# Mixture of experts: chosen rows scattered to expert regions and computed in 72 blocks, in place of every expert on every row

**Profiler page.** One profiled execution on the slowest core, in us unless ns is written; L12 is line 12 of the kernel. 1 busy time (PEld: TensorE's weight loads), 2 busy tenths in 40 slices (PEclk: granted clock), 3 DMA queues, 4 the chain that ended last, 5 costly groups with the idle time before them and its releaser, 6 DMA issues. The chain is left out here.

```text
span 11347.1 us, 139191 instructions
## 1 busy us (share of the span) xinstructions
PE 8812.6 (78%) x45074; PEld 5500.2 (48%) x45281; DVE 5923.2 (52%) x8912; ACT 5463.1 (48%) x9730; POOL 3397.9 (30%) x2514
## 2 busy tenths in 40 slices
PE   5578888888899850577777777777777769999999
PEld 4422222222377640455555555555555546666666
DVE  2266666666322123577777777777777752222222
ACT  1124444444511210577777676776777753333333
POOL 7611001111044025344444444444444420000000
PEclk6579999999866985788888888888888889999999
DMA  2221222211100222000000000000000000000000
GB/s 87 56 36 25 35 32 35 35 31 25 19 23 7 67 63 79 1 5 5 5 5 5 5 5 5 5 5 5 5 5 5 3 20 10 7 9 7 8 8 8
DMA packets 211249, 227.32 MB, mean 20 GB/s; under 512 B 29193, under 2 KB 163505, under 8 KB 210248
## 3 DMA queue, kind: packets, MB, share of 16 engines
q1 hardware_dynamic: 182008, 169.50, 7.0%
q0 software_dynamic: 28672, 50.72, 1.6%
HBM read 139.32 MB, written 88.87 MB: 20 GB/s over the span
## 5 line engine op out<-in xcount | busy, mean ns | idle before, releaser
L1855 ACT ACTIVATE m_weighed<-m_stage,m_ct 128x256 f32<-128x256 f32 x3584 | 1452.9, 470 | 790.0 <-PE m_stage L2116 782.1
L593 ACT ACTIVATE a_pt<-a_score 128x1024 f32<-128x1024 f32 x1024 | 1036.3, 1023 | 1333.5 <-PE a_score L770 1330.2
L2010 DVE TENSOR_TENSOR_SCAN m_hb<-m_da,m_u 128x1024 f32<-128x1024 f32 x640 | 1463.2, 2286 | 195.6 <-PE m_stage L2116 178.1
L656 DVE TENSOR_REDUCE a_tops<-a_work 128x1 f32<-128x512 f32 x2048 | 1279.5, 683 | 431.2 <-PE a_work L743 415.6
L2131 PE MATMUL m_y<-g_ident,m_weighed 128*128 128x128 f32 x7168 | 1143.2, 291 | 337.1 <-ACT m_weighed L1855 336.8
L2116 PE MATMUL m_stage<-g_ident,m_hb 128*128 128x128 f32 x7168 | 1181.9, 302 | 216.6 <-ACT m_weighed L1855 168.1
L1986 DVE TENSOR_TENSOR m_u<-m_work,m_dtx 128x1024 f32<-128x1024 f32 x896 | 1103.0, 1231 | 462.5 <-PE m_work L2144 339.4
L1874 ACT ACTIVATE m_da<-m_dt,m_decay 128x511 f32<-128x511 f32 (+2 forms) x2048 | 1188.4, 660 | 88.7 <-POOL m_dtx L1701 88.7
L2131 PEld LDWEIGHTS m_y<-g_ident,m_weighed 128*128 128x128 f32 x7168 | 906.5, 151 | 633.6 <-ACT m_weighed L1855 403.5
L2116 PEld LDWEIGHTS m_stage<-g_ident,m_hb 128*128 128x128 f32 x7168 | 937.1, 156 | 428.9 <-ACT m_weighed L1855 328.2
L2386 DVE SCALAR_TENSOR_TENSOR t_h<-t_down,t_comb,t_h 128x128 f32<-128x128 f32 x1024 | 288.3, 344 | 1573.0 <-PE t_down L2442 1573.0
(11 more groups left out here) (291 smaller groups left out, 12037.3 us busy)
## 6 DMA issues: line engine op xcount, KB each, us to landing
part_rows<-a_parts SPq DMA_DIRECT2D x32, 768.0 KB, 4.1
a_qs<-part_rows SPq DMA_DIRECT2D x96, 256.0 KB, 8.8
a_ks<-part_rows SPq DMA_DIRECT2D x96, 256.0 KB, 8.7
slots_x<-e_zeros SPq DMA_DIRECT2D x20, 512.0 KB, 4.8
x_rows<-slots_x SPq DMA_DIRECT2D x16, 640.0 KB
slots_y<-x_outs SPq DMA_DIRECT2D x16, 640.0 KB, 4.5
first_layer_out<-g_h SPq DMA_DIRECT2D x16, 512.0 KB, 3.3
m_hl<-first_layer_out SPq DMA_DIRECT2D x16, 512.0 KB, 4.0
```

Source lines behind the costliest of these rows:

```text
L593: nc.scalar.activation(pt[:, s % RING, :], score[s % 2][:], ACT.Exp, scale=HD ** -0.5).then_inc(s_exp, 1)
L656: ins = nc.vector.tensor_reduce(tops[:, c, col:col + 1], work[:, cols], AX_X, ALU.max)
L1855: ins = nc.scalar.activation(weighed[:, i, cut], stage[bank][:, cut], ACT.Copy, scale=ct[s][:, (t0 + t) // P, q:q + 1])
L2010: ins = nc.vector.tensor_tensor_scan(hb[:, r, d, :], da[:, DA_AT[u], d, :], ups[:], 0.0, ALU.mult, ALU.add)
```

**Starting point.**

- median of 3 runs: 11,359.76 us (11,353.56 to 11,377.07)
- profiled execution, its span: 11,348.86 us, 11,347.1 us
- PE, DVE, ACT, POOL busy: 78%, 52%, 48%, 30%
- mixture-of-experts stage: from between 9,215 and 9,300 us to the end
- its up and down matmuls (L2432, L2442): 971.1 us + 955.8 us of PE
- first layer's combine, first to last gather: 4,154.1 to 4,472.7 us
- first layer's route, first to last scatter: 3,099.5 to 3,704.8 us

**Task.**

```python
def _L1_ffn_ref(x, Wg, bg, W1, b1, W2, b2):   # H 128, FF 512, E 8, K 2
    logits = x @ Wg + bg
    w, idx = jax.lax.top_k(logits, K)
    w = jax.nn.softmax(w, axis=-1)
    h = jax.nn.silu(jnp.einsum('bsh,ehf->ebsf', x, W1) + b1[:, None, None, :])
    y = jnp.einsum('ebsf,efh->ebsh', h, W2) + b2[:, None, None, :]
    comb = jnp.einsum('bske,bsk->ebs', jax.nn.one_hot(idx, E, dtype=x.dtype), w)
    return jnp.einsum('ebsh,ebs->bsh', y, comb)
...
    h = h + _L1_ffn_ref(_layernorm(h, axis=-1), L1_ffn_Wg, L1_ffn_bg, ...)
```

**Modification.**

`moe_phase` is replaced by three phases. `moe_route_phase` takes 16 steps of 1,024 rows: norm, router, choice of two, running counts, and 16 indirect scatters of 128 rows into one region per expert of a DRAM tensor; at the end it makes tables of 72 blocks (row and expert of each) and the place of each row's outputs, and zeroes 512 rows behind each region. `moe_blocks_phase` walks over the 72 blocks of 512 rows, with rows and a pack of weights (128 x 1,156 float32) loaded for each from DRAM by the tables. `combine_phase`, now used twice, gathers two rows for each row, 256 indirect gathers in all, and adds them by weight. Small blocks of code clear semaphores ahead of four phases.

```diff
@@ combine_phase and a new helper
+def clear(nc, semaphores):
+    with nc.Block() as block:
+        @block.sync
+        def _(sp):
+            for one in semaphores:
+                sp.sem_clear(one)
-def combine_phase(nc, g, slots_y, h_out):
+def combine_phase(nc, g, slots_y, h_out, name, stats):
...
+        clear(nc, made + s_rows)
...
-                    nc.vector.bn_stats(g.stat[:, bass.ds(tile, 1), :], g.h[:, bass.ds(tile, 1), :])
+                    if stats:
+                        nc.vector.bn_stats(g.stat[:, bass.ds(tile, 1), :], g.h[:, bass.ds(tile, 1), :])
@@ moe_phase goes, these come
+RT = 8
+STEPS = TILES // RT
+ROOM = TOK + CW
+NBLK = TOK * K2 // CW + E2
...
+def moe_route_phase(nc, g, h_in, rows_x, w):
...
+        @block.sync
+        def _(sp):
...
+            sp.wait_ge(s_const, 1)
+            for e in range(E2):
+                sp.dma_start(chunk(rows_x, E2 * ROOM + e * CW), zeros[:]).then_inc(s_zero, 16)
+            sp.wait_ge(s_tab, 1)
+            for e in range(E2):
+                row = sp.value_load(tail[0:1, e:e + 1], min_val=0, max_val=E2 * ROOM - CW)
+                sp.dma_start(chunk(rows_x, row), zeros[:]).then_inc(s_zero, 16)
+            sp.wait_ge(s_zero, 2 * E2 * 16)
...
+            def scatter(c, k):
+                pool.wait_ge(s_slots, c + 1)
+                pool.sem_inc(s_pool, 1)
+                for j in range(RT):
+                    for n in range(K2):
+                        nc.gpsimd.indirect_dma_start(
+                            rows_x, bass.IndirectOffsetOnAxis(ap=slots[:, k, n, j:j + 1], axis=0), xn[:, k, j, :], None,
+                            bounds_check=E2 * ROOM - 1, oob_is_err=False).then_inc(s_scat[k], 16)
...
+            def norm(c, k, reused):
+                dve.wait_ge(s_h[k], (c - k) * 8 + 16)
+                if reused:
+                    dve.wait_ge(s_scat[k], (c - k) * (SCATTERS // 2))
+                    dve.wait_ge(s_turn, c - 1)
+                for j in range(RT):
+                    tile = c * RT + j
+                    ins = nc.vector.tensor_scalar(xn[:, k, j, :], g.h[:, bass.ds(tile, 1), :].rearrange("p o d -> p (o d)"),
+                                                  g.mean[:, bass.ds(tile, 1)], g.rstd[:, bass.ds(tile, 1)],
+                                                  ALU.subtract, ALU.mult)
+                ins.then_inc(s_xn, 1)
...
+            def step(c, k, seen_, more):
+                choose(c)
+                prefix(c)
+                if more:
+                    norm(c + 1, 1 - k, seen_ > 0)
+                slot(c, k, seen_ > 1)
...
+def moe_blocks_phase(nc, g, rows_x, rows_y, pack):
...
+            def load(n, k):
+                row = sp.value_load(g.block_row[0:1, bass.ds(n, 1)], min_val=0, max_val=LAST_ROW)
+                sp.dma_start(rows[:, k], chunk(rows_x, row)).then_inc(s_in[k], 16)
+
+            def store(n, k):
+                sp.wait_ge(s_o, n + 1)
+                sp.dma_start(chunk(rows_y, n * CW), outs[:, k]).then_inc(s_out[k], 16)
+
+            def weights(n, k):
+                e = sp.value_load(g.block_expert[0:1, bass.ds(n, 1)], min_val=0, max_val=E2 - 1)
+                sp.dma_start(cur[:, k, :], pack[:, bass.ds(e, 1), :].rearrange("p o c -> p (o c)")).then_inc(s_w[k], 16)
...
+            with sp.Fori(0, PAIRS - 1) as i:
+                for k in range(2):
+                    sp.wait_ge(s_turn, i * 2 + (k + 1))
+                    load(i * 2 + (k + 2), k)
+                    sp.wait_ge(s_down, i * 2 + (k + 1))
+                    sp.sem_inc(s_go, 1)
+                    weights(i * 2 + (k + 2), k)
+                    sp.sem_inc(s_go, 1)
+                    store(i * 2 + k, k)
...
+            def step(n, k, seen_, more):
+                pe.wait_ge(s_w[k], (n - k) * 8 + 16)
+                pe.wait_ge(s_xt, n + 1)
+                for f in range(FT):
+                    if seen_:
+                        pe.wait_ge(s_act, (n - 1) * FT + (f + 1))
+                    nc.tensor.matmul(ups[f][:], cur[:, k, f * P:(f + 1) * P], xt[:, k, :], start=True,
+                                     stop=True).then_inc(s_up, 1)
+                if more:
+                    turn(n + 1, 1 - k, True)
+                if seen_ > 1:
+                    pe.wait_ge(s_o, n - 1)
+                pe.wait_ge(s_act, n * FT + FT)
                 for j in range(CH):
+                    o = down[k][:, j * P:(j + 1) * P]
                     for f in range(FT):
+                        nc.tensor.matmul(o, hid[:, f, j * P:(j + 1) * P],
+                                         cur[:, k, OFF_DOWN + f * DM:OFF_DOWN + (f + 1) * DM], start=(f == 0), stop=False)
+                    ins = nc.tensor.matmul(o, ones[:], cur[0:1, k, OFF_OUT:OFF_OUT + DM], start=False, stop=True)
                 ins.then_inc(s_down, 1)
@@ lm_tower
-            combine_phase(nc, g, slots_y, first_out)
+            combine_phase(nc, g, slots_y, first_out, "c", True)
...
-        moe_phase(nc, g, mixed_out, out, {k[4:]: v for k, v in a.items() if k.startswith("moe_")})
+        setup_moe(nc, ctx, g)
+        moe_route_phase(nc, g, mixed_out, rows_x, {"wg": a["moe_wg"], "bg": a["moe_bg"], "upto": a["upto"],
+                                                   "iota": a["moe_iota"]})
+        moe_blocks_phase(nc, g, rows_x, rows_y, a["moe_pack"])
+        combine_phase(nc, g, rows_y, out, "o", False)
```

More of the change, by code:

```diff
@@ L84, in embed_phase @@
         s_cols = sem("id_columns_ready")
-        s_rows = [sem(f"rows_gathered{i}") for i in range(SLOTS)]
+        s_rows = [nc.alloc_semaphore(f"e_rows_gathered{i}") for i in range(SLOTS)]
         s_masked = sem("rows_masked")
@@ L898, in route_phase @@
         s_slots = sem("slots_ready")
-        s_scat = [sem(f"rows_scattered{i}") for i in range(RING)]
+        s_scat = [nc.alloc_semaphore(f"r_rows_scattered{i}") for i in range(RING)]
         s_up = sem("up_done")
@@ L1327, in combine_phase @@
         s_cols = sem("slot_columns_ready")
-        s_rows = [sem(f"rows_gathered{i}") for i in range(SLOTS)]
+        s_rows = [nc.alloc_semaphore(f"{name}_rows_gathered{i}") for i in range(SLOTS)]
         s_step = sem("vector_steps")
@@ L2205 @@
 E2, K2 = 8, 2
-def moe_phase(nc, g, h_in, out, w):
-    with ExitStack() as ctx:
-        sb = lambda name, shape, dt=F32: ctx.enter_context(nc.sbuf_tensor("t_" + name, shape, dt))
-        ps = lambda name, shape, dt=F32: ctx.enter_context(nc.psum_tensor("t_" + name, shape, dt))
-        sem = lambda name: ctx.enter_context(nc.semaphore("t_" + name))
+RT = 8
+STEPS = TILES // RT
+ROOM = TOK + CW
+NBLK = TOK * K2 // CW + E2
+OFF_DOWN = FF
+OFF_BIAS = FF + FT * DM
+OFF_OUT = OFF_BIAS + FT
+PACK = OFF_OUT + DM
@@ new lines, in setup_moe @@
+def setup_moe(nc, ctx, g):
+    sb = lambda name, shape, dt=F32: ctx.enter_context(nc.sbuf_tensor("g_" + name, shape, dt))
+    g.h = sb("h_moe", [P, TILES, DM])
+    g.gate = sb("gate_moe", [P, TILES, K2])
+    g.slot = sb("slot_moe", [P, TILES, K2], U32)
+    g.block_row = sb("block_row", [P, NBLK], I32)
+    g.block_expert = sb("block_expert", [P, NBLK], I32)
+def moe_route_phase(nc, g, h_in, rows_x, w):
+    with ExitStack() as ctx:
+        sb = lambda name, shape, dt=F32: ctx.enter_context(nc.sbuf_tensor("s_" + name, shape, dt))
+        ps = lambda name, shape, dt=F32: ctx.enter_context(nc.psum_tensor("s_" + name, shape, dt))
+        made = []
+        sem = lambda name: made.append(ctx.enter_context(nc.semaphore("s_" + name))) or made[-1]
+        RW = RT * P
@@ L2227, in moe_phase @@
[L2227 to L2232, removed]
+        tri_f = sb("tri_f", [P, P])
+        iota = sb("iota", [P, NBLK])
+        tri = sb("tri", [P, P], BF16)
+        ones = sb("ones", [P, P], BF16)
+        zeros = sb("zeros", [P, CH, DM])
+        order = sb("order", [P, RT, E2])
+        resume = sb("resume", [P, E2, RT])
@@ new lines, in moe_route_phase @@
+        xn = sb("xn", [P, 2, RT, DM])
+        xt = sb("xt", [P, RW])
+        lg = sb("lg", [P, RT, E2])
+        hot = sb("hot", [P, K2, RT, E2])
+        both = sb("both", [P, E2, RT], BF16)
+        cum = sb("cum", [P, E2, RT])
+        before = sb("before", [P, E2, RT])
+        before_b = sb("before_b", [P, E2, RT], BF16)
+        seen = sb("seen", [P, E2])
+        seen_b = sb("seen_b", [P, E2], BF16)
+        rank = sb("rank", [P, K2, TILES])
+        top = sb("top", [P, K2, RT])
+        flag = sb("flag", [P, E2, RT])
@@ new lines, in moe_route_phase @@
+        place = sb("place", [P, K2, TILES])
+        base = sb("base", [P, E2])
+        mine = sb("mine", [P, K2, TILES])
+        slot_f = sb("slot_f", [P, K2, RT])
+        slots = sb("slots", [P, 2, K2, RT], U32)
+        mix = sb("mix", [P, TILES])
+        grown = sb("grown", [P, TILES])
+        total = sb("total", [P, E2])
+        steps512 = sb("steps512", [P, NBLK])
+        over = sb("over", [P, E2, TOK // CW])
+        blocks = sb("blocks", [P, E2])
+        upto = sb("upto", [P, E2])
@@ L2233, in moe_phase @@
```

(282 more changed lines are left out.)

142 lines of the change are left out of this document (102 added, 40 removed).

**Outcome.** Change in run time: -4.7%.

The changed kernel takes 10,832.07 us (median of 4 runs, 10,826.4 to 10,835.0) against 11,356.83 us, a ratio of 0.9534 with a 95% interval of 0.9517 to 0.955: 525 us or 4.7% faster. The profiled execution took 10,835.0 us, its span is 10,833.2 us at a mean granted clock of 0.82.

The account below looks back on a forecast made before the run. TensorE, 96% busy, was taken to bound the old stage; 742 + 476 + 340 + 25 = 1,583 us would replace 2,080, about 500 us less. Predicted 10,860 us, 8 times in 10 between 10,770 and 10,970 us.

Parts of the forecast that it names:

- everything lies on the path: Whole stage: about 2,080 us is removed, and all that comes counts in full because the three new phases follow one another.
- The blocks, 742 us forecast: Expert blocks phase: 72 blocks at 10.3 us each make 742 us.
- The 10.9 us: Price of a block from first layer's experts: down, bias, turn 4.63 + 1.93 + 0.63 us, up 3.70 us.
- The 10.1 us: Price of a block from the first layer's 400 us window of 150 row tiles, less the surcharge of its 256-wide parts.
- My own forecast for leaving the bias out, 118 us: Forecast for the run without output bias: 0.41 us a row tile, 1.64 us a block, 118 us in all.
- The strongest way to the other side: Blocks: 592 KB packs land late, every block takes over 17 us, another 500 us, giving 11,370 us; slower had chance 0.03.
- a pack has a whole block to land: Blocks: the weights of block n+2 have a whole block to land.
- The route, 416 + 60 us forecast: Route: 16 steps of 26 us make 416 us; loads ahead and tables and zeroed tails behind add an estimated 60 us.
- The 3.5 us for norm and slots: Route: estimated time for norm and slots in each step, part of the 26 us a step.
- The combine and the changes of phase, 340 + 25 us forecast: Combine: 256 gathers, 318.6 us from first to last, 340 us with ends; changes of phase and cleared semaphores 25 us.

**Why the prediction was right.**

**The main cause.** TensorE did 256 expert units of 8.0 us, and now does 72 blocks of 10.49 us. The stage of 2,077 us became 465 us of route, 763 us of blocks and 326 us of combine, 1,554 us together, and the kernel is 525 us faster (ratio 0.9534, 0.9517 to 0.955). That the blocks not computed are what pays, and not the new form, was shown by running 144 blocks in the same form: the kernel took 11,584 us, 752 us more (10.48 us for each added block) and more than the kernel before.

**That everything lies on the path.** The prediction took the three phases as one after the other and added them up. That held: in the route and the combine TensorE is idle or at a granted clock of 0.50 while GpSimd issues DMAs, and in the blocks GpSimd does nothing. The gain of 2,077 - 763 = 1,314 us on TensorE is paid back to six tenths by 791 us of sorting and gathering rows.

**The blocks, 742 us forecast, 763 us measured.** The prediction priced a block at 10.3 us, between two readings of the first layer's experts, 10.9 and 10.1 us. It was 0.19 us short, and the ends (8 us beyond 72 x 10.49) were not counted. That it came so near is partly luck, since neither reading measured a block. The 10.9 us added up busy times by line, and these overlap: with the 256-wide up matmuls (31.4 us) the lines sum to 412.1 us in a window of 400, of which TensorE is busy for 383.4. The 10.1 us does not come out of the window as the prediction says: 150 row tiles in 400 us are 10.67 us for four, and the surcharge of the 256-wide parts takes off only 0.13. The same trace has the price as the distance between starts (timeline of TensorE, 3,800 to 3,860 us, kernel before):

```profile
3803.01 3.70 PE L1278 MATMUL x_up<-x_xt,x_w_up 128*128 128x512 f32 x8
...
3813.50 3.70 PE L1278 MATMUL x_up<-x_xt,x_w_up 128*128 128x512 f32 x8
...
3823.98 1.99 PE L1278 MATMUL x_up<-x_xt,x_w_up 128*128 128x256 f32 x8
...
3829.54 3.70 PE L1278 MATMUL x_up<-x_xt,x_w_up 128*128 128x512 f32 x8
```

Units of 512 rows took 10.49 and 10.48 us there, one of 256 rows 5.56.

What makes a block dearer than an old unit is not the weights: with the weights of the first two blocks used for all, the kernel took 10,837.99 us, no less. It is mostly the bias. The rows added up gave four bias matmuls 1.93 us a block; without them a block took 8.05 us, so they cost 2.44 us. (The old unit's 8.0 us is made up otherwise: its up and down matmuls alone repeat every 7.00 us, as from 10,116.14 to 10,123.14 us in the trace before; the rest is its share of turning, router and waits.) With the bias spread over 128 rows, 127 of them zero, a block took 8.94 us and the kernel 10,718.67 us, 113 us less. My own forecast for leaving the bias out, 118 us, was too small (166 us measured, 175 us by the stage's length), since it took only the interval from the bias's start to the next matmul's and not what the matmuls ahead of it and behind it lose, some 0.1 us each.

The Trainium skill says in "TensorEngine Tiling (Array Packing)", section Key Properties, that changing the tiling mode drains TensorE. The price of 0.61 us for the one-row matmul against 0.22 us for the full one agrees with a cost of changing over, though no run here shows that this mode is what changes.

**The strongest way to the other side.** The prediction saw one way to a slower kernel, at a chance of 0.03: weight packs of 592 KB (578.0 KB as the trace counts them) that land too late. They landed in 3.9 us, 5.1 us at most, with a block of 10.49 us to land in, and leaving out all but the first two loads gained nothing. The forecast that a pack has a whole block to land is shown.

**The route, 416 + 60 us forecast, 414 + 51 us measured.** The prediction read from the code that the scatters of a step can't begin before those of the step before have landed and norm and slots are done, and gave a step 26 us; it measured 25.9. Sixteen scatters back to back are 20.4 us. That this wait, and not TensorE at half clock or the DMA queue, makes 25.9 us a step of them was shown with four buffers for the normed rows: 256 scatters took 326.9 us in place of 414.0, and the kernel 10,754.5 us, 78 us less. The 3.5 us for norm and slots was an estimate, and the step came out right with it.

**The combine and the changes of phase, 340 + 25 us forecast, 326 us measured.** The combine has the same 256 gathers at the same pace as in the first layer (318.7 us against 318.6); I gave its ends 14 us too much. The 25 us for changes of phase were counted twice in part: the 12.5 us from the last scatter to the first up matmul, for one, lie inside the route's 51 us of ends. The errors, +21 for the blocks, -11 for the route, -14 and -25 for the rest, partly cancel; they add up to -29 us, and 10,860 us forecast became 10,832 us. The three mechanisms were right; that the sum was only 28 us off owes something to this cancelling.

**What to carry to other kernels.**

Going from dense to chosen experts pays by the TensorE time of the units saved, less the indirect DMAs it needs; here 256 scatters and 256 gathers issued back to back, 1.28 and 1.25 us each, are some 645 us. Break-even, an estimate from the gain and the price of a block, lies near 72 + 525 / 10.5 = 122 blocks. Where indirect DMAs from one engine set the pace, give their sources enough buffers that the issuing engine never waits for a landing (four in place of two gave 78 us here). Price a repeated piece of work by the distance between the starts of two repeats, not by adding up busy times, which overlap: the 10.49 us of a block stood in the trace before, in the first layer. A bias added by a one-row matmul between matmuls of 128 rows should be priced by leaving it out, not by its record.

**What the hardware showed that was not expected.**

- A one-row float32 matmul (1 x 128 against 1 x 128) among 128-row ones cost 0.61 us at a granted clock of 1.00, the same with 128 rows 0.22 us. The records give 321 and 275 ns, so most of the difference stands in no record of its own; it shows only in the distance between starts (1.50, 1.12 and 0.92 us a row tile with the one-row bias, the full bias and none), about half of it in the matmuls ahead of the one-row matmul and behind it. On weight loads the trace agrees with the Trainium skill, "TensorE: Matmul & The Clock Gate", section "LDWEIGHTS (loading the stationary operand)", which says that a load takes as long with few rows as with 128: 182 ns for one row, 192 ns for 128. So the load's record does not hold the extra time.
- 106 GB/s of DMA traffic beside TensorE took nothing from it: 387.04 us busy in 400 with it and with 50 GB/s.
- The start of the stage, behind phases that do the same work, wandered by 24 us over seven traces (9,267.4 to 9,291.1 us), more than some of the effects asked about; the stage's own length came out at 1,553.7 us and, with the weights loaded once, 1,554.2 us.
